# A Mamba layer with a ternary FFN: the tail of the last 512 tokens worked in two halves of 256 tokens

## The edit

The work behind the last scan is split into two halves of 256 tokens, `h` = 0 and 1.

- TensorE multiplies the output tiles 0 to 2 (`KT_WHOLE`) for all 512 tokens as before, and the tiles 3 to 15 first for half 0 and then for half 1, 256 columns at a time. The sums over channels are taken for two output tiles of one half together, at the places of `SUMS_AT`, half 0 into one PSUM bank and half 1 into another.
- VectorE makes the additions of half 0 for all 16 tiles, then of half 1 for tiles 3 to 15. For tiles 0 to 2 of half 1, ScalarE copies the scaled product out of PSUM and GpSimd adds the early part.
- The chain of small operations is taken twice, on 128 x 2 values. The first is placed between the additions of half 1, as are the first three pieces of the sum `e * ff + r`.
- GpSimd normalises and stores the four pieces of half 0. ScalarE normalises and SyncE stores the four pieces of half 1.
- `e` is transposed in eight transfers of one half and four tiles each, where it was eight of 512 tokens and two tiles. Squares are taken for two tiles of a half at once. The row sums of `r` squared are placed at other tiles (`SRR_LAST`, `SRR_LAST_V`).

The functions `last_ser`, `last_scale` and `last_arg` hold the same operations as `last_scale` and `last_norm` of before, on the two columns of a half.

```diff
-ROWS_LAST = ("m2", "srd", "var", "ve", "epse", "rs2", "sb", "v2r", "v2",
-             "num", "a", "d", "rd", "f1", "ff", "ffe",
-             "ffs", "mean2", "two", "mm", "q1", "q", "arg", "nmr")
+ROWS_VAR = ("m2", "srd", "var", "ve", "epse", "rs2", "sb")
+ROWS_HALF = ("v2r", "v2", "num", "a", "d", "rd", "f1", "ff", "ffe", "ffs",
+             "mean2", "two", "mm", "q1", "q", "arg", "nmr")
 AROWS_LAST = ("lv", "v", "w", "rv", "lnq", "rq")
 
-ST_LAG = 3
-
-SRR_LAST = (5, 8)
-
-SRR_LAST_V = (6, 9)
+KT_WHOLE = 3
+
+SUMS_AT = {(0, 5): (0,), (0, 7): (1,), (0, 9): (2,), (0, 11): (3,),
+           (0, 13): (4,), (0, 15): (5,), (1, 3): (6,), (1, 4): (7,),
+           (1, 6): (8,), (1, 7): (9,), (1, 9): (10,), (1, 11): (11,),
+           (1, 13): (12,), (1, 15): (13, 14, 15)}
+
+SRR_LAST = (0, 3)
+
+SRR_LAST_V = (2, 6)
...
+            s.e_tmp = s.h[:, 2:4, :, :].rearrange("p k n t -> p (k n t)"
+                                                  ).bitcast(F32)
...
+    def e_quad(s, h, q):
+
+        quad = s.g[:, q, :, :] if h == 0 else s.C_rep[:, q, :, :]
+        return quad.rearrange("p n t -> p (n t)")
+
+    def e_half(s, h, kt):
+        return s.e_quad(h, kt // 4)[:, kt % 4 * HL:(kt % 4 + 1) * HL]
+
+    def e_pair(s, i):
+        h, q = divmod(i, NKT // 2)
+        return s.e_quad(h, q // 2)[:, q % 2 * TL:(q % 2 + 1) * TL]
+
+    def ps_half(s, h, kt):
+        if kt < KT_WHOLE:
+            return s.ps_late(kt)[:, h * HL:(h + 1) * HL]
+        return s.ps_late(kt + h * (NKT - KT_WHOLE))[:, 0:HL]
+
+    def ps_sum(s, h, q, b):
+        bank = s.ps_m if h else s.ps_y
+        return bank[:, HL + q * 2 + b:HL + q * 2 + b + 1]
+
+    def ps_sums(s, h, q):
+        bank = s.ps_m if h else s.ps_y
+        return bank[:, HL + q * 2:HL + q * 2 + 2]
+
+    def ps_sq(s, h, b):
+        bank = s.ps_m if h else s.ps_y
+        return bank[:, b * 128:(b + 1) * 128]
+
+    def wait_e(s, e, h, kt):
+
+        if h == 1 and kt < KT_WHOLE:
+            e.wait_ge(s.sem["e_ev_p"], kt + 1)
+        else:
+            e.wait_ge(s.sem["e_ev_v"], kt + 1 + h * (NKT - KT_WHOLE))
 
     def last_tokens(s, buf):
 
         return buf[:].rearrange("p b c -> p (b c)").rearrange(
             "p (j b c) -> p j b c", b=NTB, c=128)
+
+    def last_halves(s, buf):
+
+        return buf[:].rearrange("p b c -> p (b c)").rearrange(
+            "p (h j b c) -> p h j b c", h=2, b=2, c=128)
 
...
-        for q in range(NKT // 2):
-            s.sync_et_last(e, q)
-        for i in range(2 * NTB):
-            tb, half = divmod(i, 2)
+        for h in range(2):
+            for q in range(NKT // 4):
+                s.sync_et_last(e, h, q)
+        for i in range(NTB):
+            tb, half = 2 + i // 2, i % 2
             row = LAST * TL + tb * 128
             col = slice(half * DM // 2, (half + 1) * DM // 2)
             e.wait_ge(S["o_ev_l"], i + 1)
             e.dma_start(out=s.out_d[row:row + 128, col],
                         in_=s.r2_late[tb][:, col]).then_inc(S["out_st"], 16)
-        e.wait_ge(S["out_p"], LAST * NTB * 16)
-        e.wait_ge(S["out_st"], 2 * NTB * 16)
+        e.wait_ge(S["out_p"], (LAST * NTB + NTB) * 16)
+        e.wait_ge(S["out_st"], NTB * 16)
 
...
-    def sync_et_last(s, e, q):
-        S = s.sem
-        e.wait_ge(S["e_ev_v"], 2 * q + 2)
-        if q == 0:
+    def sync_et_last(s, e, h, q):
+        S = s.sem
+        if h == 0 and q == 0:
             e.wait_ge(S["sq"], LAST * NTB)
+        if h == 1 and q == 0:
+            s.wait_e(e, 1, KT_WHOLE - 1)
+        s.wait_e(e, h, 4 * q + 3)
         e.dma_start_transpose(
-            out=s.last_tokens(s.eT)[:, 2 * q:2 * q + 2, :, :].rearrange(
+            out=s.last_halves(s.eT)[:, h, 4 * q:4 * q + 4, :, :].rearrange(
                 "p j b c -> p (j b) c"),
-            in_=s.e_last_pair(q)).then_inc(S["et_l"], 16)
+            in_=s.e_quad(h, q)).then_inc(S["et_b" if h else "et_a"], 16)
 
...
+        for kt in range(KT_WHOLE):
+            s.gpsimd_e(e, kt)
+        for i in range(NTB):
+            s.gpsimd_norm_last(e, i)
+
+    def gpsimd_e(s, e, kt):
+
+        S = s.sem
+        e.wait_ge(S["e_cp"], kt + 1)
+        e.wait_ge(S["part_ev"], kt + 1)
+        e.tensor_tensor(s.e_half(1, kt), s.e_tmp[:, kt * HL:(kt + 1) * HL],
+                        s.part(kt)[:, HL:TL], ALU.add
+                        ).then_inc(S["e_ev_p"], 1)
+
+    def gpsimd_norm_last(s, e, i):
+
+        S = s.sem
+        t = s.t
+        tb, half = divmod(i, 2)
+        col = slice(half * DM // 2, (half + 1) * DM // 2)
+        out = s.r2_late[tb][:, col]
+        row = LAST * TL + tb * 128
+        n = LAST * NTB + i + 1
+        e.wait_ge(S["s_ev"], i + 1)
+        e.wait_ge(S["row_t"], n_last(0, "nmr"))
+        e.tensor_scalar(out, out, t("rq")[:, tb:tb + 1],
+                        t("nmr")[:, tb:tb + 1], ALU.mult, ALU.add
+                        ).then_inc(S["o_ev_p"], 1)
+        e.wait_ge(S["o_ev_p"], n)
+        e.dma_start(out=s.out_d[row:row + 128, col], in_=out
+                    ).then_inc(S["out_p"], 16)
 
...
-        for kt in range(3, NKT):
-            s.ffn_rest(e, kt, PART[kt], NDT)
-            s.ffn_mean(e, kt)
-            if kt == ST_LAG:
-                e.wait_ge(S["mrow_ev"], NCH)
-                e.matmul(s.ps_st, s.eye_b[:], s.zero_b[:], start=True,
-                         stop=False, skip_group_check=True)
-            if kt >= ST_LAG:
-                s.sums_mm(e, kt - ST_LAG)
-        for kt in range(NKT - ST_LAG, NKT):
-            s.sums_mm(e, kt)
-
-    def sums_mm(s, e, kt):
-
-        S = s.sem
-        e.wait_ge(S["e_ev_v"], kt + 1)
-        for tb in range(NTB):
-            cols = slice(tb * 128, (tb + 1) * 128)
-            e.matmul(s.ps_m[:, cols], s.e_last(kt)[:, cols],
-                     s.r_b[:, (LAST * NDT + kt) % NR, cols],
-                     start=(kt == 0), stop=(kt == NKT - 1),
+        for h in range(2):
+            for kt in range(KT_WHOLE, NKT):
+                s.rest_half(e, h, kt)
+                if h == 0 and kt == KT_WHOLE:
+                    e.wait_ge(S["mrow_ev"], NCH)
+                    for bank in (s.ps_y, s.ps_m):
+                        e.matmul(bank[:, HL:HL + 4], s.eye_b[:],
+                                 s.zero_b[:, 0:4], start=True, stop=False,
+                                 skip_group_check=True)
+                for i in SUMS_AT.get((h, kt), ()):
+                    s.sums_mm(e, i)
+
+    def rest_half(s, e, h, kt):
+        S = s.sem
+        if h == 0:
+            e.wait_ge(S["wr%d" % kt], 16)
+        n = kt + h * (NKT - KT_WHOLE)
+        if n >= 6:
+            e.wait_ge(S["e_ev_v"], n - 5)
+        if 6 <= n < 6 + KT_WHOLE:
+            e.wait_ge(S["e_cp"], n - 5)
+        cols = slice(h * HL, (h + 1) * HL)
+        for dt in range(PART[kt], NDT):
+            e.matmul(s.ps_half(h, kt), s.w_rest(kt, dt),
+                     s.r_b[:, (LAST * NDT + dt) % NR, cols],
+                     start=(dt == PART[kt]), stop=False,
                      skip_group_check=True)
-        for q, ap in enumerate((s.e_last(kt), s.prod[:, kt % 4, :])):
-            if q == 1:
-                e.wait_ge(S["sq_l"], kt + 1)
-            for tb in range(NTB):
-                mm = e.matmul(s.ps_st[:, q * NTB + tb:q * NTB + tb + 1],
-                              ap[:, tb * 128:(tb + 1) * 128],
+        e.matmul(s.ps_half(h, kt), s.cw[:, kt, :], s.mean_b[:, cols],
+                 start=False, stop=True, skip_group_check=True
+                 ).then_inc(S["ffn_mm"], 1)
+
+    def sums_mm(s, e, i):
+
+        S = s.sem
+        h, q = divmod(i, NKT // 2)
+        for kt in (2 * q, 2 * q + 1):
+            s.wait_e(e, h, kt)
+            for b in range(2):
+                tb = 2 * h + b
+                cols = slice(tb * 128, (tb + 1) * 128)
+                blk = s.e_half(h, kt)[:, b * 128:(b + 1) * 128]
+                e.matmul(s.ps_sq(h, b), blk,
+                         s.r_b[:, (LAST * NDT + kt) % NR, cols],
+                         start=(kt == 0), stop=(kt == NKT - 1),
+                         skip_group_check=True)
+                e.matmul(s.ps_sum(h, 0, b), blk, s.avg_b[:, 0:1],
+                         start=False, stop=(kt == NKT - 1),
+                         skip_group_check=True)
+        e.wait_ge(S["sq_l"], i + 1)
+        for kt in (2 * q, 2 * q + 1):
+            for b in range(2):
+                at = kt % 2 * HL + b * 128
+                mm = e.matmul(s.ps_sum(h, 1, b),
+                              s.prod[:, i % 8, at:at + 128],
                               s.avg_b[:, 0:1], start=False,
                               stop=(kt == NKT - 1), skip_group_check=True)
         mm.then_inc(S["st_mm"], 1)
...
-            elif kt >= 6:
-                e.wait_ge(S["e_ev_v"], kt - 5)
...
+        for kt in range(KT_WHOLE):
             e.wait_ge(S["e_ev_v"], kt + 1)
-            if kt >= 4:
-                e.wait_ge(S["st_mm"], kt - 3)
```

(289 more changed lines are left out.)

13 lines of the change are left out of this document (1 added, 12 removed).

## The program it belongs to

```python
def _layernorm(x, axis=-1, eps=1e-5):
    m = jnp.mean(x, axis=axis, keepdims=True)
    v = jnp.var(x, axis=axis, keepdims=True)
    return (x - m) / jnp.sqrt(v + eps)

# attention part (D_INNER 2048, D_STATE 16, DT_RANK 128)
x_dbl = jnp.einsum('bld,kd->blk', x, x_proj_w)
delta_un, Bm, Cm = x_dbl[..., :128], x_dbl[..., 128:144], x_dbl[..., 144:]
delta = softplus(jnp.einsum('blr,dr->bld', delta_un, dt_proj_w) + dt_proj_b)
A = -jnp.exp(A_log)
state = exp(delta * A) * state + delta * Bm * x      # along the 2048 tokens
y = sum over the 16 states of state * Cm, + x * D_param

# ffn part
out = jnp.einsum('bln,nk->blk', x, weight) * scale
v_norm = jnp.maximum(norm(out), 1e-7)
out = out * (jnp.tanh(v_norm) / (v_norm + 1e-7))
out = out * jnp.minimum(0.99 / jnp.maximum(norm(out), 1e-7), 1.0)

x = _layernorm(x + attention(x))
x = _layernorm(x + ffn(x))
```

## Baseline

| | us |
|---|---|
| median of three runs | 1272.91 |
| lowest and highest of them | 1218.8, 1274.48 |
| the profiled execution's own time | 1221.52 |
| span of its slowest core (core 0) | 1220.0 |

### Profiler output for the unedited kernel

How to read it: one execution, slowest core, us unless ns; L and a number is a source line. 1 busy time by engine, 2 the same in 40 slices (tenths; PEclk the granted TensorE clock), 3 DMA queues, 4 the chain that set the end, 5 groups by cost and what they waited for, 6 DMA issues and landing times.

```text
span 1220.0 us, 29168 instructions; the slowest of 8 cores (1210.8 to 1220.0 us)
## 1 busy us (share of the span) xinstructions
PE 933.7 (77%) x9304; PEld 609.6 (50%) x9304; DVE 1155.6 (95%) x606; ACT 977.0 (80%) x1719; POOL 863.2 (71%) x646
## 2 busy tenths in 40 slices
PE   4566566766689997757679998866669999689992
PEld 1344444545456565445446555544446565455551
DVE  1999989999999999999999999999999999999966
ACT  1677767777788799999878799998868789999954
POOL 2997757666985565699996556688997565579940
PEclk9588988899899999988799999889889999899996
DMA  8699999998659997546579899555478977468976
GB/s 115 94 147 154 156 139 138 158 134 135 130 125 163 179 189 118 89 111 128 118 151 175 169 176 162 77 105 105 127 155 143 195 157 149 85 132 218 219 159 170
DMA packets 410595, 175.45 MB, mean 144 GB/s; under 512 B 376976, under 2 KB 394992, under 8 KB 408912
## 3 DMA queue, kind: packets, MB, share of 16 engines
q1 hardware_dynamic: 389920, 142.01, 63.7%
...
## 4 chain that ended last, share of the span: by engine, by line
DVE 24%; issue 19%; ACT 18%; PE 15%; POOL 10%; DMA 7%; SPq 5%; ACTq 0%; DVEq 0%; POOLq 0%
DVE h L1667 24%; ACT dae_x L1270 9%; ACT dae_x L1268 5%; PE pa L943 4%; PE pb L1023 3%; POOL r_b L792 3%; POOL g L691 3%; DMA hT<-h 2%; SPq L492 2%; DMA c_dtw<-dtw 2%; PE pb L922 2%; SPq L548 1%; DMA w_sl<-wbf 1%; DMA out<-r_b 1%; POOL r_b L806 1%
## 5 line engine op out<-in xcount | busy, mean ns | idle before, releaser
L1667 DVE TENSOR_TENSOR_SCAN h<-dae_x,pa 128x1024 bf16<-128x1024 f32 x512 | 1117.6, 2262 | 17.2 <-PE pa L943 8.8
L691 POOL TENSOR_TENSOR g<-h,C_rep 128x1024 bf16<-128x1024 bf16 x255 | 541.0, 2126 | 259.9 <-DVE h L1667 252.3
L943 PE MATMUL pa<-diagB,uT 128*128 128x128 bf16 x4096 | 362.1, 230 | 229.4 <-DVE h L1667 222.2
L1268 ACT ACTIVATE dae_x<-delta,c_A 128x512 f32<-128x512 bf16 x512 | 367.0, 717 | 156.6 <-DVE h L1667 155.0
L943 PEld LDWEIGHTS pa<-diagB,uT 128*128 128x128 bf16 x4096 | 271.5, 102 | 385.0 <-issue 360.0
L1270 ACT ACTIVATE dae_x<-delta,c_A 128x511 f32<-128x511 bf16 x512 | 361.7, 706 | 0.0
L1023 PE MATMUL pb<-r_b,w_sl 128*128 128x512 bf16 x768 | 197.6, 379 | 8.0 <-DMA w_sl<-wbf 8.0
L922 PE MATMUL pb<-diagC,hT 128*128 128x128 bf16 x2032 | 171.7, 233 | 4.1 <-DMA hT<-h 4.1
L922 PEld LDWEIGHTS pb<-diagC,hT 128*128 128x128 bf16 x2032 | 142.1, 106 | 26.2 <-issue 15.9
L903 PE MATMUL pb<-g,eye_b 128*128 128x512 bf16 x258 | 108.9, 422 | 5.2 <-POOL g L691 5.2
L1023 PEld LDWEIGHTS pb<-r_b,w_sl 128*128 128x128 bf16 x768 | 71.2, 98 | 78.0 <-issue 10.8
...
## 6 DMA issues: line engine op xcount, KB each, us to landing
...
```

Source lines behind the costliest of these rows:

```text
L691: e.tensor_tensor(s.g[:, g % NG, :, :], s.h[:, p, :, :], s.c_rep(p), ALU.mult).then_inc(S["cmul"], 1)
L943: mm = e.matmul(s.ps_b[:, k % 2, n, tb * 128:(tb + 1) * 128], s.uT[:, j % 3, tb, :], s.diagB[:, p, tb, n, :], start=True, stop=True, skip_ ...
L1268: e.activation(s.dae_x[:, k % 3, 0, :], s.delta[:, j % 3, :], AF.Exp, scale=s.c_A[:, n:n + 1])
L1667: e.tensor_tensor_scan(s.h[:, p, :, :].rearrange("p n t -> p (n t)"), s.dae_x[:, k % 3, :, :].rearrange("p n t -> p (n t)"), s.ps_b[:, k % ...
```

## Forecast, written ahead of the run

Store traffic was taken to set the last 16 us; VectorE's 34.4 us plus 3 us of waits, then 8.7 us of transfers from about 1210, end near 1218.5 against 1220.0. Forecast 1271.4 us, 1.5 off the median, range 1214 to 1276.

## On the chip

Change in run time: +0.82%.

The change made the kernel slower: 1229.86 us (median of five, 1226.55 to 1230.97) against 1220.97 us (median of five of the kernel before; its first three, shown above, had two slow executions among them, and the comparison leaves those out). The ratio is 1.0082, 95% interval 1.0065 to 1.0099, or about 10 us.

What follows compares the result with a forecast made beforehand.

Steps and rivals of the forecast that it cites:

- three parts in series: Kernel's end before: FFN rest to 1195.5 us, token chain to 1201.3, then eight sums with norms to 1212.3, and stores.
- the 8 us named: Behind the last scan: store traffic sets the last 16 us, with the norms only 8 us ahead of it.
- VectorE's list: VectorE's work from 1174.5 us: 34.4 us plus some 3 us of waits, last sum ending near 1212.
- additions: VectorE in the tail: 29 half additions at about 0.39 us each, 11.3 us.
- row sums: VectorE in the tail: two row sums of r squared, 4.4 us.
- variance and two chains: VectorE in the tail: variance 1.5 us; two token chains instead of one, about 3.8 us each, 7.5 us.
- The sums: VectorE at the tail's end: eight sums `e * ff + r`, 9.7 us.
- The waits: VectorE in the tail: some 3 us of waits on ScalarE and TensorE.
- the move: Row sums at the tail's start: priced only as 4.4 us of VectorE work, no wait for their input listed.
- its norm of 1024 columns: GpSimd's late norm in the tail: should cost half of the 2.06 us for 2048 columns.
- The slower side: VectorE stalls at the interleaved chain, holding PSUM banks: two of 3 us, end about 1224; over 2% slower 0.01.
- The level: Whole kernel: 1.5 us off the earlier median of 1272.9 gives 1271.4 us.

## Afterwards

### Why the prediction was wrong

The prediction was a small gain, 1.5 us; the kernel became about 10 us slower (ratio 1.0082, 1.0065 to 1.0099). Times with a plus sign count from VectorE's first addition behind the last scan, and are means of eight cores.

**The main cause.** VectorE is the one serial engine from the first addition of the tail to its last sum, and in halves it needs 45.1 us for that stretch instead of 36.5. The largest piece is the second token chain. An operation on 128 x 2 values takes the 0.16 us of one on 128 x 4, so a chain for half the tokens is hardly cheaper, and it came with waits for ScalarE. With the first half's chain left out (the first half is then scaled by other values, and the output is not the reference's), small operations, their gaps and these waits fell by 6.1 us and the last sum came 3.9 us earlier, as VectorE then waited more for TensorE. Putting the row sums of `r` squared back to later places gave 2.5 us, and taking GpSimd's norms away from VectorE's sums 1.1 us. With all three at once the last sum came 7.4 us earlier, of the 8.6 us that were lost, and the kernel took the time of the one before (ratio 0.9997, 0.9974 to 1.0020). The 0.9 us by which 29 half additions exceed 16 whole ones stays in every one of these kernels.

**What bounds the tail before: half right.** The prediction had three parts in series, FFN rest, chain, and sums with stores, and said that the stores set the last 16 us. They were busy, but they were hardly behind: the last norm ended at +37.8 and the core at +44.4, 6.5 us later. In the changed kernel, with half of the bytes meant to be gone by then, it is still 5.1 us. So the stores gave about 1.4 us in what was measured, not the 8 us named; some 5 us remain behind the last norm even in the kernel with all three edits (5.1 us), whose first three stores were issued 5 us and more before its second half's. Single cores lie between 4.9 and 7.7 us before and 4.1 and 6.4 after, so the 1.4 us is a rough figure.

**The size of VectorE's list: the step that failed.** The prediction listed 34.4 us of work and 3 us of waits, 37.5 in all; 45.1 were measured. The work was close in most terms: additions 12.3 for 11.3, row sums 4.5 for 4.4, variance and two chains with the gaps inside them 9.3 for 9.0. The sums took 11.1 for 9.7. The waits were the large miss: 8.0 us for 3, of which 3.0 for ScalarE, 3.0 for TensorE and 1.9 for a DMA transfer. The 3 us had no row behind it; in the kernel before, the same stretch held 5.2 us of waits for TensorE alone.

**Where the waits for ScalarE come from.** Of the 3.0 us, 2.5 are in the first half's chain (1.17 and 1.28 us on the slowest core). Both times VectorE had handed over its values some 2 us before ScalarE began: ScalarE's part of the chain stands in its program order behind squares of the second half, which wait for later additions of VectorE. So these waits come from the place that this kernel gives the chain on ScalarE, and need not belong to a second chain as such. Another place was not tried.

**The wait that was not in the list.** The diff moves the row sums of `r` squared to the very start of the tail. There their input was still being transposed: VectorE waited 1.80 us and ScalarE 1.26 us, and since ScalarE's squares and TensorE's sums stand behind it in program order, TensorE stood still for 2.76 us. Its granted clock then fell from 1.00 to 0.51, that is from 2.4 to 1.2 GHz, for about 3 us, and five matmuls of 256 columns took 1.23 us instead of 0.71. With the row sums later the clock stayed at 1.00 over these additions on all eight cores. The prediction took the move for free. Of the 2.5 us that the later places gave back, 1.7 us are VectorE's own wait for the transposes, and only about 0.5 us are waits for TensorE: the gap and the lower clock look worse than they were. The Trainium skill, "TensorE: Matmul & The Clock Gate", Part 1, says that the engine's default state is the throttled one and that activity releases it; the trace agrees, though not every gap was followed by a fall: a gap of 2.08 us on one core of the same run was not.

**GpSimd as a helper.** The prediction priced its norm of 1024 columns at half of 2.06 us and nothing on VectorE. Beside VectorE's additions it took 1.20 us, but beside VectorE's sums one right behind another 3.27 us, and 4.31 us on six of the eight cores. Two of the eight sums rose from 1.28 us, one to 1.81 and one to 2.05 us; with the norms on ScalarE the eight sums took 9.7 instead of 11.1 us. The Trainium skill, "GPSIMD Engine Reference", section 1 (Specifications), says that its SBUF interfaces are shared with VectorE, with contention where VectorE's instruction has two SBUF inputs. The trace agrees: the sums read two SBUF tensors, and either a sum or the norm beside it was slow, while an addition whose one tensor comes from PSUM kept its 0.48 us beside the same norm.

**The slower side that the prediction named.** It was that stalls of VectorE's list at the small chain, holding TensorE's banks, would cost 3 us (its two stalls of 3 us, added to its own end at 1218.5, give 1224.5, which is 4.5 us above the 1220.0 before). The stalls came, but shorter (1.17 and 1.28 us, and 1.52 us of TensorE). And holding the additions is not what hurt: with the first half's factors and all sums put behind the last addition, this ended 5.7 us earlier and the last sum 1.0 us later. What VectorE has to do and wait for counts, more than where in its list the chain stands.

**The level.** The 1271.4 us hung on a median of three runs between 1218.8 and 1274.5; over five runs the kernel before stands at 1220.97 us. For a change of the tail the level says nothing; the difference is the forecast.

**Left open.** Of the 10 us the tail shows 7.2, and the first addition comes 0.8 us later. And it was not tried whether a correct kernel in halves can save the second chain's waits by another order on ScalarE or by other work in their place; with the chain gone entirely, and the other two edits, the time was merely level with the kernel before.
